# A state-space convolution whose block products are cut into two 64-column halves, with routing logits laid out by token group

**Profiler page.** How to read it: one execution, slowest core, us unless ns; L and a number is a source line. 1 busy time by engine, 2 the same in 40 slices (tenths; PEclk the granted TensorE clock), 3 DMA queues, 4 the chain that set the end, 5 groups by cost and what they waited for, 6 DMA issues and landing times.

```text
span 123.4 us, 1879 instructions
## 1 busy us (share of the span) xinstructions
PE 118.7 (96%) x702; PEld 100.6 (82%) x702; DVE 67.3 (55%) x171; ACT 38.9 (32%) x64; POOL 15.8 (13%) x55
## 2 busy tenths in 40 slices
PE   4999999999999989999999999999999999999991
PEld 4987588468888868887878888789999999999991
DVE  0096747998988799677799606002242234224331
ACT  4144704654904329971053591070000000000000
POOL 4143000300888800000000000000000000000000
PEclk9999999999999999999999999999999999999999
DMA  3899995000000000000060899992629999994233
GB/s 83 209 365 243 419 433 222 4 0 3 0 0 0 0 5 0 3 0 0 8 221 0 236 274 272 276 272 47 213 92 280 311 371 370 381 394 188 85 123 135
DMA packets 10552, 20.15 MB, mean 163 GB/s; under 512 B 2160, under 2 KB 2832, under 8 KB 10128
## 3 DMA queue, kind: packets, MB, share of 16 engines
q1 hardware_dynamic: 10400, 19.98, 50.0%
q10 hardware_dynamic: 144, 0.07, 0.2%
HBM read 15.76 MB, written 5.59 MB: 173 GB/s over the span
## 4 chain that ended last, share of the span: by engine, by line
PE 94%; DVE 2%; issue 1%; POOL 1%; ACT 0%; POOLq 0%; DVEq 0%
PE cv L753 30%; PE bank L706 8%; PE bank L708 8%; PE bank L709 8%; PE cv L759 4%; PE bank L720 3%; PE bank L693 3%; PE ps_h L667 3%; PE bank L722 3%; PE bank L721 3%; PE bank L696 3%; PE ps_h L670 3%; PE ps_h L673 3%; PE bank L699 3%; PE ps_r L649 2%; PE cv L649 2%
## 5 line engine op out<-in xcount | busy, mean ns | idle before, releaser
L753 PE MATMUL cv<-x,g 128*128 128x256 f32 (+1 forms) x248 | 37.4, 314 | 0.0
L753 PEld LDWEIGHTS cv<-x,g 128*128 128x128 f32 x248 | 35.9, 191 | 1.7
L540 DVE COPY_PREDICATED x<-mask,cv 128x512 f32<-128x512 int32 (+1 forms) x16 | 11.5, 716 | 28.9 <-PE cv L753 28.9
L706 PE MATMUL bank<-x_hi,w_hi 128*128 128x512 f32 x48 | 19.0, 395 | 0.0
L709 PE MATMUL bank<-x_lo,w_hi 128*128 128x512 f32 x48 | 18.7, 390 | 0.0
L708 PE MATMUL bank<-x_hi,w_lo 128*128 128x512 f32 x48 | 18.7, 389 | 0.0
L347 ACT ACTIVATE x<-bank 128x512 f32<-128x512 f32 x16 | 9.6, 599 | 16.5 <-PE bank L722 15.3
L434 DVE TENSOR_TENSOR x_lo<-x,x_hi 128x512 fp32r<-128x512 f32 x16 | 10.4, 686 | 1.5 <-ACT x_hi L302 1.4
L709 PEld LDWEIGHTS bank<-x_lo,w_hi 128*128 128x128 f32 x48 | 9.0, 188 | 1.9
L706 PEld LDWEIGHTS bank<-x_hi,w_hi 128*128 128x128 f32 x48 | 9.0, 188 | 1.8
L708 PEld LDWEIGHTS bank<-x_hi,w_lo 128*128 128x128 f32 x48 | 9.0, 188 | 1.8
(11 more groups left out here) (171 smaller groups left out, 138.2 us busy)
## 6 DMA issues: line engine op xcount, KB each, us to landing
g<-shifts SPq DMA_DIRECT2D x32, 256.0 KB, 5.7
y<-x SPq DMA_DIRECT2D x15, 256.0 KB, 4.8
x<-xt SPq DMA_DIRECT2D x3, 1024.0 KB, 9.0
shifts<-kpad SPq DMA_DIRECT2D x2, 640.0 KB, 4.1
w_f<-wt SPq DMA_DIRECT2D x4, 256.0 KB, 5.7
x<-xt SPq DMA_DIRECT2D x4, 256.0 KB, 6.0
a_f<-at SPq DMA_DIRECT2D x1, 256.0 KB, 7.1
b_f<-bt SPq DMA_DIRECT2D x1, 256.0 KB, 4.9
```

The source lines that it names most:

```text
L540: V.copy_predicated(o, m_, ps[:, 0:nh * KB * B].rearrange("p (h f) -> p h f", h=nh))\
L706: T.matmul(bank[o][:], w_hi[:, k, P * o:P * (o + 1)], x_hi[:, t % 2, k], start=(k == 0), stop=False)
L753: last = T.matmul(acc[:, i, d:KB], g[:, q % SLOTS, h % 2, P * d:P * (d + 1)], x1(t)[:, h % ROWS, 0:KB - d], start=(d == 0), stop=(d == KB ...
```

**Timings so far.**

| what | before |
|---|---|
| median of 3 runs (lowest to highest) | 126.39 us (126.33 to 127.0) |
| the profiled execution: its own time, its span | 126.03 us, 123.4 us |
| TensorE busy | 118.7 us (96% of the span), 702 matmul records |
| VectorE, ScalarE, GpSimd busy | 67.3, 38.9, 15.8 us |
| granted TensorE clock | full in every slice |
| chain that ended last | TensorE 94%; the block products (L753) alone 30% |
| TensorE's waits for another engine | 1.6 us for `ident` at the start, 0.4 us for `hg_lo` before L720 |
| loads of `g` | 32 of 256 KB, 5.7 us from issue to landing |

**Reference program.**

```python
y = x + x @ W^T + 2 * sum over the two best experts e of gate_e * (x @ A_e^T) @ B_e^T     # layer 1
    logits = x @ Wr^T + 5 * onehot(language of the sequence); top 2 of 8; gates = softmax of the two
z = y + mask * (causal convolution of y over 512 steps with K_h, + D_h * y)              # layer 2
    K_h[l] = 2 Re sum_n C'_hn exp(l dt_h A_hn),  h = 0..31;  mask = step < length of the sequence
x: (64 sequences, 32 heads, 512), f32; output (64, 32, 512)
```

**Change tried.** Three things. Each Toeplitz block is multiplied as two products with 64 columns of the stationary operand, whose results go to partitions 0 to 63 and 64 to 127 of the same bank. The logits go to a column group by token group (128 tokens) instead of by feature block, and the four feature blocks accumulate in PSUM: one 128 x 128 square a tile, one transposition instead of four, one copy for tile 0 and one for tiles 1 to 3, and no addition of parts on VectorE. The last head is computed, selected and stored in two parts, output blocks 2 and 3 first and then 0 and 1, each in a bank of its own.

```diff
--- before.py
+++ after.py
@@ -26,6 +26,7 @@
 FAR = -3.0e38
 WARM = 15
 SLOTS = 8
+HALF = P // 2
 SPREAD = 16
 FALL = P // SPREAD
 COLS = 4
@@ -79,7 +80,7 @@
         len_i, len_f = sb("len_i", [P, B], I32), sb("len_f", [P, B])
         pos, mask = sb("pos", [P, KB, B]), sb("mask", [P, KB, B], I32)
         bias = sb("bias", [P, E])
-        part = sb("part", [P, TILES, TOK])
+        part = sb("part", [P, TILES, P])
         NJ = (TILES - 1) * SUB
         lg, lg2, eq, sel1, sel2 = (sb(n, [P, NJ, E]) for n in ("lg", "lg2", "eq", "sel1", "sel2"))
         m1, m2, rm, dm, e2, den, g1, g2 = (sb(n, [P, NJ]) for n in ("m1", "m2", "rm", "dm", "e2", "den", "g1", "g2"))
@@ -136,15 +137,13 @@
 
             return x[:, t].rearrange("p k n -> p (k n)").rearrange("p (h k b) -> p h k b", h=ROWS, k=KB)
 
-        UNITS = [(2 * q, 2, (cv0, cv1)[q % 2]) for q in range(H // 2 - 1)] + [(H - 2, 1, cv1), (H - 1, 1, ps_r)]
+        UNITS = [(2 * q, 2, (cv0, cv1)[q % 2], 0, KB) for q in range(H // 2 - 1)]
+        UNITS += [(H - 2, 1, cv1, 0, KB), (H - 1, 1, ps_r, KB // 2, KB), (H - 1, 1, bank[0], 0, KB // 2)]
         PER_TILE = ROWS // 2
 
         def units_of(t):
 
-            return range(PER_TILE * t, PER_TILE * (t + 1) + (t == TILES - 1))
-
-        R_BANK = [ps_r, cv0, cv1, ps_r]
-        RT_BANK = [cv0, cv0, cv1, ps_r]
+            return range(PER_TILE * t, PER_TILE * (t + 1) + 2 * (t == TILES - 1))
 
         block = ctx.enter_context(nc.Block())
 
@@ -194,11 +193,11 @@
 
             def store(n):
 
-                h0, nh, _ = UNITS[n]
+                h0, nh, _, o0, o1 = UNITS[n]
                 sp.wait_ge(s_sel, n + 1)
-                o = x1(h0 // ROWS)[:, h0 % ROWS:h0 % ROWS + nh].rearrange("p h k b -> p (h k b)")
-                c0 = (h0 % 2) * KB * B
-                sp.dma_start(y[h0 // 2][:, c0:c0 + nh * KB * B], o).then_inc(s_y, 16)
+                o = x1(h0 // ROWS)[:, h0 % ROWS:h0 % ROWS + nh, o0:o1].rearrange("p h k b -> p h (k b)")
+                c0, c1 = (h0 % 2) * KB * B + o0 * B, ((h0 % 2) + nh - 1) * KB * B + o1 * B
+                sp.dma_start(y[h0 // 2][:, c0:c1], o).then_inc(s_y, 16)
 
             store_kernels(0)
             copy_kernels(0)
@@ -309,10 +308,12 @@
                 for k in range(KB):
                     high_part(t, k)
 
-            def parts_of_logits(t):
-
-                act.wait_ge(s_logit, t + 1)
-                S.activation(part[:, t], R_BANK[t][:], ACT.Copy).then_inc(s_part, 1)
+            def logits_out(first, last):
+
+                act.wait_ge(s_logit, last + 1)
+                tiles = slice(first, last + 1)
+                S.activation(part[:, tiles], cv0[:].rearrange("p (t n) -> p t n", n=P)[:, tiles], ACT.Copy)\
+                 .then_inc(s_part, 1)
 
             def softmax_exp(n, nj):
 
@@ -370,16 +371,14 @@
                 S.activation(w_hi[:, k], w_f[:, k], ACT.Copy).then_inc(s_w_hi, 1)
             act.wait_ge(s_a, 16)
             S.activation(a_hi[:], a_f[:], ACT.Copy).then_inc(s_a_hi, 1)
-            parts_of_logits(0)
+            logits_out(0, 0)
             act.wait_ge(s_b, 16)
             S.activation(b_hi[:], b_f[:], ACT.Copy).then_inc(s_b_hi, 1)
             softmax_exp(0, SUB)
             high_parts(1)
             gate(0)
             gated_high(0)
-            parts_of_logits(1)
-            parts_of_logits(2)
-            parts_of_logits(3)
+            logits_out(1, 3)
             first_layer(0)
             high_parts(2)
             softmax_exp(1, NJ)
@@ -451,13 +450,11 @@
             def route(n, tiles):
 
                 nj = SUB * len(tiles)
-                for i, t in enumerate(tiles):
-                    dve.wait_ge(s_lgt, t + 1)
-                    parts = RT_BANK[t][:].rearrange("p (j k e) -> p j e k", j=SUB, e=GROUP)[:, :, 0:E]
-                    V.tensor_reduce(lg[:, SUB * i:SUB * (i + 1)], parts, AX, ALU.add).then_inc(s_lg, 1)
-                dve.wait_ge(s_lg, tiles[-1] + 1)
+                dve.wait_ge(s_lgt, tiles[-1] + 1)
+                across = cv1[:].rearrange("p (j e) -> p j e", e=GROUP)[:, SUB * tiles[0]:SUB * (tiles[-1] + 1), 0:E]
                 l_, l2, a_, b_ = lg[:, 0:nj], lg2[:, 0:nj], sel1[:, 0:nj], sel2[:, 0:nj]
-                step(V.tensor_tensor(l_, l_, bias[:, None, :].to_broadcast([P, nj, E]), ALU.add))
+                V.tensor_tensor(l_, across, bias[:, None, :].to_broadcast([P, nj, E]), ALU.add).then_inc(s_lg, 1)
+                dve.wait_ge(s_lg, n + 1)
                 best(l_, m1, sel1, nj)
                 step(V.scalar_tensor_tensor(l2, a_, FAR, l_, ALU.mult, ALU.add))
                 best(l2, m2, sel2, nj)
@@ -533,12 +530,12 @@
             def selected(t):
 
                 for n in units_of(t):
-                    h0, nh, ps = UNITS[n]
+                    h0, nh, ps, o0, o1 = UNITS[n]
                     dve.wait_ge(s_conv, n + 1)
-                    m_ = mask[:].rearrange("p k b -> p (k b)")[:, None].to_broadcast([P, nh, KB * B])
-                    o = x1(t)[:, h0 % ROWS:h0 % ROWS + nh].rearrange("p h k b -> p h (k b)")
-                    V.copy_predicated(o, m_, ps[:, 0:nh * KB * B].rearrange("p (h f) -> p h f", h=nh))\
-                     .then_inc(s_sel, 1)
+                    m_ = mask[:, o0:o1].rearrange("p k b -> p (k b)")[:, None].to_broadcast([P, nh, (o1 - o0) * B])
+                    o = x1(t)[:, h0 % ROWS:h0 % ROWS + nh, o0:o1].rearrange("p h k b -> p h (k b)")
+                    c = ps[:].rearrange("p (h f) -> p h f", h=2)[:, 0:nh, o0 * B:o1 * B]
+                    V.copy_predicated(o, m_, c).then_inc(s_sel, 1)
 
             dve.wait_ge(s_x0[0], 16)
             V.tensor_copy(x_hi[:, 0, 0], x[:, 0, 0]).then_inc(s_x_hi, 1)
@@ -640,22 +637,17 @@
 
                 if t == 0:
                     pe.wait_ge(s_wr, 16)
-                if t == 1:
-                    pe.wait_ge(s_lg, 1)
-                if t == 3:
-                    pe.wait_ge(s_gt_s, 1)
                 for k in range(KB):
                     pe.wait_ge(*((s_x[t], 16) if t else (s_x0[k], 16)))
-                    last = T.matmul(R_BANK[t][GROUP * k:GROUP * (k + 1), :], wr_s[:, k], x[:, t, k],
-                                    start=True, stop=True)
+                    for j in range(SUB):
+                        last = T.matmul(cv0[GROUP * j:GROUP * (j + 1), P * t:P * (t + 1)], wr_s[:, k],
+                                        x[:, t, k, P * j:P * (j + 1)], start=(k == 0), stop=(k == KB - 1))
                 last.then_inc(s_logit, 1)
 
             def logits_across(t):
 
-                pe.wait_ge(s_part, t + 1)
-                for j in range(SUB):
-                    last = T.transpose(RT_BANK[t][:, P * j:P * (j + 1)], part[:, t, P * j:P * (j + 1)], ident[:])
-                last.then_inc(s_lgt, 1)
+                pe.wait_ge(s_part, min(t, 1) + 1)
+                T.transpose(cv1[:, P * t:P * (t + 1)], part[:, t], ident[:]).then_inc(s_lgt, 1)
 
             def low_rank_in(t):
 
@@ -677,7 +669,7 @@
 
                 if t:
                     pe.wait_ge(s_wide, t)
-                    pe.wait_ge(s_lg, TILES)
+                    pe.wait_ge(s_lg, 2)
                     pe.wait_ge(s_gt_s, t)
                 else:
                     pe.wait_ge(s_gates, 1)
@@ -749,9 +741,12 @@
                     acc = ps[:].rearrange("p (h o b) -> p h o b", h=2, o=KB)
                     for i in range(nh):
                         h = h0 + i
-                        for d in range(KB):
-                            last = T.matmul(acc[:, i, d:KB], g[:, q % SLOTS, h % 2, P * d:P * (d + 1)],
-                                            x1(t)[:, h % ROWS, 0:KB - d], start=(d == 0), stop=(d == KB - 1))
+                        for d in range(o1):
+                            lo = max(o0, d)
+                            for c0 in (0, HALF):
+                                last = T.matmul(acc[c0:c0 + HALF, i, lo:o1],
+                                                g[:, q % SLOTS, h % 2, P * d + c0:P * d + c0 + HALF],
+                                                x1(t)[:, h % ROWS, lo - d:o1 - d], start=(d == 0), stop=(d == o1 - 1))
                     last.then_inc(s_conv, 1)
 
             pe.wait_ge(s_ident, 1)
```

**Forecast.** TensorE, working through the block products without a break from about 82 us, was taken to bound the end. Sum: 126.4 - 3.4 (halves) - 1.2 (transpositions) + 0.2 (weight reloads) = 122.0 us, 8 in 10 between 120.7 and 124.3.

**After the run.** Change in run time: -3.8%.

The kernel takes 121.52 us (121.01 to 122.18), against 126.36 us for the kernel before; the ratio is 0.962, with a 95% interval of 0.959 to 0.966. The profiled execution has a span of 118.8 us against 123.4.

A forecast was written before the change was run, and what follows sets the result against it.

The forecast's parts named there:

- The main cause: Block products of the last stage: full-width weight loads outlast the short products, 0.12 us a head, hidden by two half loads.
- halves run side by side: Block products on TensorE: two column groups overlap as in the logits, 1.69 ns a column, so a head takes 1.08 us.
- The last stage: Block products of 32 heads: halves save 3.9 us, of which 3.4 is counted because of twice the instructions.
- The transpositions: Logit transpositions on TensorE: sixteen become four at 0.10 us each, 1.2 us saved.
- The reload of logit weights: Logits on TensorE: same columns but weights reloaded more often, perhaps 0.2 us lost.
- The wait for `hg_lo`: TensorE's later wait for VectorE's result: should not grow, since three VectorE reductions fall away.
- The last head in two parts: End of the kernel: the last copy gets shorter but one store is added, zero net.
- The loads of `g`: Loads for the later pairs of heads: some microseconds ahead, should stay ahead at a faster pace.
- The strongest way to a slower kernel: Block products: halves take turns, each streaming 640 columns alone, 30 us more, about 156 us; chance of slower 0.05.

**Why the prediction was right, and where its steps were off.**

The prediction was 122.0 us; 121.5 was measured, in the range and faster as forecast. Of the 0.5 us between them, 0.3 is time outside the profiled span, which went with the change of the logits and which no term had. The main cause is as the prediction named it: in the full-width order each head lost 0.11 us to weight loads that could not keep up with its two records of 64 streamed columns. Two products with half of the stationary operand each, started within 0.01 us of each other, hide that. The trace shows it step by step (0.27 and 0.11 us where like records take 0.22 and 0.06), and two runs that leave the 64-column product out confirm it: without it a pair of heads takes 1.96 us at full width and 1.95 us in halves, while with it 2.41 and 2.18.

- That halves run side by side was read from the logits, whose four column groups start their loads together. That holds: the 16 records of a head in halves take 1.09 us, where 8 at full width took 1.20.
- The last stage: 3.4 us forecast, 3.45 measured (38.62 to 35.17). The gain was first put at 3.9 (0.12 us times 32 heads, which is 3.8) and trimmed to 3.4 for twice the instructions. That step was wrong, and the size came out right by luck: the number of instructions cost nothing in pace, since with four products of 32 columns in place of each, four times as many, a pair took 2.17 us. What the 3.9 had too high is the difference a head. At full width the pace is 1.20 us and not 1.207, which counts in the run-out of the last product, and in halves it is 1.09 and not 1.08, which was read off the logits (their two bursts take 0.86 us in the rows, put at 0.87). That is 0.11 us a head or 3.6 in all, and 0.1 of it is lost at the two ends of the stage. Outside this stage, the step from the last product of layer 1 to the first half takes 0.33 us where it took 0.23, which the prediction did not have.
- The transpositions: 1.2 us forecast. Three now take 0.24 us where twelve took 1.23, and the one of the first tile takes 0.03 us in place of four that took 0.36: 1.3 us.
- The reload of logit weights: 0.2 us forecast, about 0.06 measured (three tiles took 2.71 us and now 2.76; the first 1.00 and now 1.01).
- The wait for `hg_lo`: forecast not to grow; it grew from 0.41 to 0.53 us. That step failed, by 0.1 us: counted from the first product of layer 1, TensorE got there 1.30 us earlier and VectorE's `hg_lo` was ready only 1.18 us earlier. The chain that ended last runs through VectorE here, so by this trace, less work for TensorE between 22.6 us and this point would have gained nothing more. With the logits changed alone the way to the first block product fell by 1.19 us and the kernel took 124.8 us, ratio 0.987.
- The last head in two parts: zero forecast. From the end of the last product to the end of the span it took 2.60 us before and 2.54 after, with 2.60 and 2.59 in two runs with the last head in one part. That is at most 0.06 us, and no run changed this alone.
- The loads of `g`: forecast to stay ahead, and TensorE waited for none of them in the kernel after. But the margin is not large: in halves without the 64-column product, at 1.95 us a pair, TensorE was idle for 2.1 us waiting for them in one execution.
- The strongest way to a slower kernel was two halves that take turns, priced at 30 us. The change issues them next to each other, and they do not. With all four products of one half issued ahead of the four of the other, the kernel took 140.6 us, 14.5 more than the kernel before beside it (126.1) and 17 more than with the halves next to each other (123.3): the price was too high, because the next half already starts beside the last three records of the one before.

**What to carry to other kernels.**

When TensorE looks fully busy, read the start-to-start steps of single records and compare like with like: a record that takes longer than its twin is likely to be waiting, as here, and a load that outlasts a short product is easily missed in a busy share of 96%. In this kernel, cutting the stationary operand into column groups gave nothing to the stream itself (1.95 against 1.96 us a pair without the short product), only to loads that showed, and only where products of different groups were issued next to each other (2.18 us a pair, 3.25 when issued in turn). Stop at the width that hides the loads: four products of 32 columns kept the pace of two of 64 (2.17 against 2.18 us a pair), and the one execution was slower, 127.0 us.

**What the runs showed of the hardware that was not expected.**

- With four products of 32 columns in place of each, TensorE stopped for 0.83 and 2.46 us. Between the two stops its trace has 127 product records and as many loads, 254 instructions. That kernel has 1,024 more TensorE instructions than the one with only the halves (512 product records and as many loads), and 11 instruction packets in the profile instead of 7, so a packet holds about 256. The distance of the stops thus fits one packet. The trace has such a packet moving from 103.93 to 104.89 us and the next from 110.53 to 111.69, and TensorE went on 1.28 and 1.51 us after their ends. In both stops the DMA engines were fully busy (shares of 1.07 and 1.03), but so they were between them (1.06). That TensorE waited there for its own instructions, and that the loads of `g` and the stores held them up, is an inference; no run took the traffic away.
- Products of different column groups do not always start in the order of issue: with the four products of one half issued ahead of those of the other, a product began 0.10 to 0.27 us before three that were issued ahead of it.
